# Second attention without loops, with the causal triangle added by VectorE in the row-maxima instruction instead of by matmuls

### Which function is being tuned?

```python
scores = jnp.einsum('bhqd,bhkd->bhqk', Q, K) / scale          # 16 heads of 16 channels
causal = jnp.triu(jnp.ones((l, l), bool), 1)
scores = jnp.where(causal[None, None], jnp.asarray(-1000000000.0, x.dtype), scores)
...
scores = scores * head_gates[:, :, None, None]
attn = jax.nn.softmax(scores, axis=-1)
out = jnp.einsum('bhqk,bhkd->bhqd', attn, V)
```

### What does the change do?

VectorE's reduction of each block (maximum, negated) becomes an instruction with two inputs: it adds a mask in f32 to the scores, multiplies by -1, takes the minimum over the row, and also writes the masked scores as bf16 to a scratch tile, `junk`, that nobody reads. The mask is 512 columns wide, zero except for the triangle in its last 128 columns; each block takes the last n columns of it. The four mask matmuls of a head in `scores` are gone; those in `weights` stay. VectorE waits at each head for its own signal from two heads before, so that the two halves of `junk` are free. All hardware loops of the second attention are written out, on all engines, so that indices and semaphore values become constants.

```diff
-        mask_s = sb("mask_s", [P, P], BF16)
+        mask_s = sb("mask_s", [P, SEQ])
+        junk = sb("junk", [P, 2, WIDTH], BF16)
...
-            aff(mask_s[:, :], ALU.is_ge, MASKED, 0, -1, 1).then_inc(const, 1)
+            aff(mask_s[:, SEQ - P:], ALU.is_ge, MASKED, 0, -1, 1).then_inc(const, 1)
...
-        def steps(eng, step, ch=None, marks=0):
+        def steps(step):
...
-            with eng.Fori(0, (BATCH - 4) // 2) as i:
...
-                step(2 * i + 3, 1, half=i + 1)
-                step(2 * i + 4, 0, half=i + 2)
...
-            step(BATCH - 1, 1)
+            for k in range(3, BATCH):
+                step(k, k % 2)
...
-                with pe.Fori(0, HG) as j:
+                for j in range(HG):
...
-                    with dve.Fori(0, HG - 1) as j:
+                    for j in range(HG - 1):
...
             def maxima(k, par, h):
                 first = 3 * (HEADS * (k - 1) + h)
                 to = lambda i: mneg[:, 1 - par, bass.ds(h, 1), i]
-                red = lambda i, src: V.tensor_reduce(to(i), src, AX.X, ALU.max, negate=True)
+                spot = {3: 0, 2: 512, 0: 896, 1: 1024}
+
+                def red(i, src):
+                    n = (i + 1) * P
+                    return V.tensor_tensor_reduce(junk[:, h % 2, spot[i]:spot[i] + n], src, mask_s[:, SEQ - n:], -1.0, -MASKED, ALU.add, ALU.min, to(i))
+
+                wait(dve, smax, first)
                 dve.wait_ge(s_ps, first + 1)
                 red(3, p_s[:, 0, :]).then_inc(smax, 1)
...
             def scores(k, par, h):
...
                         hi = lo + (i + 1) * P
-                        mm(p_s[:, m, lo:hi], query(i), keys(i), start=True, stop=False, skip_group_check=True)
-                        last = mm(p_s[:, m, hi - P:hi], ident_b[:, :], mask_s[:, :], start=False, stop=True, skip_group_check=True)
+                        last = mm(p_s[:, m, lo:hi], query(i), keys(i), start=True, stop=True, skip_group_check=True)
```

More of the change, by code:

```diff
@@ L1253, in steps @@
             step(2, 0, proj=True, s=True, t=True, fin=False)
-            with eng.Fori(0, (BATCH - 4) // 2) as i:
-                if ch:
-                    ch.enter(i, 2 * marks)
-                step(2 * i + 3, 1, half=i + 1)
-                step(2 * i + 4, 0, half=i + 2)
-            if ch:
-                ch.leave((BATCH - 4) // 2)
-            step(BATCH - 1, 1)
+            for k in range(3, BATCH):
+                step(k, k % 2)
             step(BATCH, 0, proj=False)
@@ L1276, in _, with step @@
                 sp.dma_start(bias3[i:i + 1, :], bpart[0:1, i, :]).then_inc(bias_in, 16)
-            def step(k, par, proj=True, s=True, t=True, fin=True, half=None):
-                if proj and not (isinstance(k, int) and k == BATCH - 1):
+            def step(k, par, proj=True, s=True, t=True, fin=True):
+                if proj and k < BATCH - 1:
                     sp.wait_ge(staged, BT * (k + 1))
@@ L1310, in _ @@
                 sp.dma_start(ks[KR:KM, par, :, :].rearrange("p h (i n) -> p (h i) n", n=P), ones_b[0:3, :].unsqueeze(1).to_broadcast([3, HEADS * BT, P])).then_inc(ones_in, 16)
-            steps(sp, step)
+            steps(step)
             sp.wait_ge(x_out, 16 * BATCH)
@@ L1348, in step @@
                 if t:
-                    with pool.Fori(0, HG) as j:
+                    for j in range(HG):
                         pool.wait_ge(va_ok, k - 1)
@@ L1361, in step @@
                     pool.tensor_tensor(vs[:, 0, :, :], va[:, 1 - par, 1, :, :], vs[:, 1, :, :], ALU.add).then_inc(vs_ok, 1)
-            steps(pool, step, ch, 3)
+            steps(step)
         @block.scalar
@@ L1431, in step @@
                 if t:
-                    with act.Fori(0, HG) as j:
+                    for j in range(HG):
                         group = HG * (k - 2) + j
@@ L1439, in step @@
                                 nc.scalar.activation(pt[:, g, lo:hi], p_t[:, :, :].rearrange("p a n -> p (a n)")[:, lo:hi], ACT.Exp).then_inc(exp_ev, 1)
-            steps(act, step)
+            steps(step)
         @block.vector
@@ L1576, in _ @@
             normalise(0)
-            steps(dve, step, ch, 5)
+            steps(step)
         @block.tensor
@@ L1626, in _, with step @@
             pe.sem_inc(ot_ok, 1)
-            def step(k, par, proj=True, s=True, t=True, fin=True, half=None):
-                half = k // 2 if half is None else half
+            def step(k, par, proj=True, s=True, t=True, fin=True):
+                half = k // 2
                 if t:
@@ L1766, in sums @@
                 last.then_inc(pv_ps, 1)
-            steps(pe, step)
+            steps(step)
 def build(nc, x, a, b, ffn, tables, out):
```

### Where does the old version spend its time?

One profiled execution on the slowest core, in us unless ns is written; L12 is line 12 of the kernel. 1 busy time (PEld: TensorE's weight loads), 2 busy tenths in 40 slices (PEclk: granted clock), 3 DMA queues, 4 the chain that ended last, 5 costly groups with the idle time before them and its releaser, 6 DMA issues. The chain is left out here.

```text
span 3237.6 us, 45295 instructions
## 1 busy us (share of the span) xinstructions
PE 2576.5 (80%) x14125; PEld 1699.4 (52%) x14125; DVE 1758.7 (54%) x3288; ACT 884.8 (27%) x1566; POOL 972.9 (30%) x542
## 2 busy tenths in 40 slices
PE   1866656644659999976599999999998867899998
PEld 1544434433546666643255555555555457566666
DVE  6499999996442222227456656665665436222221
ACT  0222222210441100101044444444444445001110
POOL 0156666663261111110342333233232016111111
PEclk6978787776659999988599999999999865899999
DMA  3000000000752332232845565655556045223331
GB/s 141 1 0 27 33 32 36 29 26 14 278 207 78 117 117 94 105 102 85 130 88 99 95 104 104 98 95 95 104 98 99 28 169 194 84 99 112 111 113 47
DMA packets 221324, 298.54 MB, mean 92 GB/s; under 512 B 20573, under 2 KB 195709, under 8 KB 218186
## 3 DMA queue, kind: packets, MB, share of 16 engines
q1 hardware_dynamic: 202122, 253.54, 31.8%
q0 software_dynamic: 12448, 32.64, 2.8%
q10 hardware_dynamic: 6688, 11.54, 1.0%
HBM read 197.09 MB, written 101.07 MB: 92 GB/s over the span
## 5 line engine op out<-in xcount | busy, mean ns | idle before, releaser
L1567 DVE TENSOR_REDUCE b_mneg<-b_p_s 128x512 f32 (+7 forms) x1024 | 430.9, 483 | 56.5 <-PE b_p_s L1741 48.9
L1439 ACT ACTIVATE b_pt<-b_p_t 128x512 f32<-128x512 f32 (+1 forms) x512 | 342.7, 704 | 316.5 <-PE b_p_t L1753 315.4
L1740 PE MATMUL b_p_s<-b_ks,b_qs 96*128 x1024 | 251.2, 312 | 23.3 <-DMA b_ks<-parts 20.0
L1752 PE MATMUL b_p_t<-b_qs,b_ks 99*128 x1024 | 238.2, 304 | 27.0 <-DVE b_xr L1529 12.1
L542 PE MATMUL a_p_c<-a_ident,a_grp 128*128 128x128 f32 x512 | 80.9, 314 | 213.5 <-DVE a_grp L440 213.5
L1079 PE MATMUL n_p_y<-n_w,n_hT 128*128 128x256 f32 x1024 | 225.0, 380 | 1.6 <-issue 0.8
L1079 PE MATMUL m_p_y<-m_w,m_hT 128*128 128x256 f32 x1024 | 225.0, 380 | 1.5 <-issue 0.8
L1070 PE MATMUL n_p_h<-n_xeT,n_w 128*128 128x512 f32 x512 | 224.0, 596 | 0.9 <-DVE n_xeT L964 0.9
L1070 PE MATMUL m_p_h<-m_xeT,m_w 128*128 128x512 f32 x512 | 224.0, 596 | 0.9 <-DVE m_xeT L964 0.9
L1079 PEld LDWEIGHTS n_p_y<-n_w,n_hT 128*128 128x128 f32 x1024 | 193.2, 190 | 31.0 <-issue 5.3
L1079 PEld LDWEIGHTS m_p_y<-m_w,m_hT 128*128 128x128 f32 x1024 | 193.2, 190 | 30.9 <-issue 5.3
(11 more groups left out here) (414 smaller groups left out, 4900.7 us busy)
## 6 DMA issues: line engine op xcount, KB each, us to landing
m_w<-in_L_ffn_w SPq DMA_DIRECT2D x32, 1024.0 KB, 8.6
n_w<-in_L_ffn_w SPq DMA_DIRECT2D x32, 1024.0 KB, 8.3
parts<-b_qp SPq DMA_DIRECT2D x16, 1536.0 KB, 6.0
b_qs<-parts SPq DMA_DIRECT2D x192, 128.0 KB, 4.5
b_ks<-parts SPq DMA_DIRECT2D x192, 128.0 KB, 7.4
rows<-m_ye ACTq DMA_DIRECT2D x16, 520.0 KB, 16.2
m_xe<-rows SPq DMA_DIRECT2D x16, 520.0 KB, 3.6
n_xe<-rows SPq DMA_DIRECT2D x16, 520.0 KB, 3.6
```

The costliest lines, as they stand in the source:

```text
L1439: nc.scalar.activation(pt[:, g, lo:hi], p_t[:, :, :].rearrange("p a n -> p (a n)")[:, lo:hi], ACT.Exp).then_inc(exp_ev, 1)
L1567: red = lambda i, src: V.tensor_reduce(to(i), src, AX.X, ALU.max, negate=True)
L1740: mm(p_s[:, m, lo:hi], query(i), keys(i), start=True, stop=False, skip_group_check=True)
L1752: mm(p_t[:, bank, lo:lo + SEQ - j * P], key(j), queries(j), start=True, stop=False, skip_group_check=True)
```

### What were the times without the change?

| what | value |
|---|---|
| median of 3 runs | 3230.7 us (3229.79 to 3235.12) |
| span of the profiled execution | 3237.6 us |
| PE busy over the span | 2576.5 us (80%) |
| DVE busy | 1758.7 us (54%) |
| ACT busy | 884.8 us (27%) |
| POOL busy | 972.9 us (30%) |
| PE busy, 2000 to 2100 us | 92.84 of 100 us, granted clock 1.00 |
| DVE busy, 2000 to 2100 us | 61.45 of 100 us |
| one group of four heads, 2022.96 to 2032.43 us | 9.47 us: PE busy 9.44, DVE 7.42, ACT 5.38 |

### What happened to the run time?

The edit saved 1.0% of the run time.

| kernel | median | runs | ratio to before |
|---|---|---|---|
| before | 3232.9 us | 4 | 1 |
| changed | 3201.7 us (3197.1 to 3203.0) | 4 | 0.9896, 95% interval 0.9882 to 0.9910 |

The kernel became faster by 1.0%, 31 us. The profiled executions differ by 38 us: 3237.6 us before, 3199.3 us after.

What follows compares the result with a forecast made beforehand. The prediction held that VectorE's maxima set the pace inside each four-head group. It summed +58 us for the new instruction and -20 for mask matmuls to +38, took off 8 for constants, and forecast 3260 us, range 3208 to 3325.

Steps and rivals of the forecast that it cites:

- +58 us for the new VectorE instruction: Second attention's row maxima: dearer instruction adds +50 us over 56 groups, some 8 us at step ends and scores-alone step.
- -20 for the mask matmuls and their gap: Removing 1024 mask matmuls in the scores saves about 0.3 us a group; -20 us enters the sum.
- -8 for constants in place of registers: At the step boundaries, constant operands take another 8 us off the forecast.
- VectorE sets the pace: 1.70 us a head.: Inside a four-head group, VectorE takes maxima almost without pause, 1.70 us a head, and so limits the group.
- 0.17 us gaps: VectorE's idle gaps between maxima inside a group; 0.17 us counted on the path that dropping mask matmuls shortens.
- three heads of maxima, 0.45 us, the sums and 1.4 us of first scores: A 9.43 us group: 5.3 us maxima, 0.45 until sums, 2.3 sums, 1.4 first weights and scores.
- 0.08 us for each of four: Estimated extra for accumulator write-out per new VectorE instruction, four a head: 2.0 us a head in place of 1.70.
- Constants for registers may give a little more.: Written-out loops turn register operands into constants; a small extra gain, taken as 8 us at step boundaries.
- -17 to -22 us: Gain from removing mask matmuls over the 56 groups with both kinds of scores, about 0.3 us a group.
- The strongest way to the other side: New VectorE instruction costs what the reduction does, 1.70 us a head: kernel takes 3210 us; faster by over 0.2%: 0.25.

### Why was the prediction wrong?

**The main cause.** The kernel became 1.0% faster because TensorE's hardware loops were written out. With those alone written out, and mask matmuls, reductions and all other loops as before, the kernel took 3200.2 us, ratio 0.9898; the whole change has 0.9896. Its profiled execution has 3,759 instructions fewer (45,295 to 41,536) and the same matmuls; what is gone are the register, address and branch instructions between them.

**The sum.** The forecast added +58 us for the new VectorE instruction, -20 for the mask matmuls and their gap, and -8 for constants in place of registers. Taken one after another the runs gave: loops written out alone, -37 us (3234.5 to 3197.2); the new instruction on top, +14 (3211.2); the mask matmuls dropped, -9 (3201.7) by the medians, or about -14 by the ratios to the kernel before (0.9939 to 0.9896). By the medians that makes -32 in place of +30. The largest miss, and the one that turned the sign, is the +58; the next is the -8.

**How it acts.** Each score bank has one copy, so TensorE and VectorE hand the banks to each other head by head. With register instructions ahead of its matmuls TensorE falls behind by about 0.1 us a head: in the kernel before, the sums begin 5.7 to 5.8 us after the group's first maxima, with TensorE's loops written out 5.46. From the sums to the next group's first maxima it is 3.69 us in both kernels. The group went from 9.47 to 9.11 us with the change, to 9.14 with TensorE's loops alone and to 9.06 with all loops and no move of the mask. A second part of the gain lies between steps, from the last sums of a step to the first maxima of the next: 29.4 to 29.8 us before, 28.85 with TensorE's loops written out. Together that is about 2 us a step, 1.2 in the four groups and 0.8 between steps. This order of events is read from the timelines; what the loops are worth is measured.

The Trainium skill, "Runtime: NRT & Kernel Launch", instruction fetch mechanics, says that a taken branch to code that isn't in the prefetched pages stalls the fetch, and that this is one reason why kernels prefer full unrolling. The trace shows no such stall at TensorE's loop branches. The 3.69 us that hold the inner loop's branch are the same without it, and of the stretches between steps those that hold the outer loop's branch are the shorter ones (29.4 against 29.8 us). Whether the waits against registers or the address arithmetic cost most was not separated.

**"VectorE sets the pace: 1.70 us a head."** This step failed. The timeline showed reductions back to back, and the forecast took the 1.70 us for VectorE's own time. The same program on VectorE took 1.65 us a head once TensorE was written out, and 1.63 with constants. A part of the 1.70, and the 0.17 us gaps with it, was lateness of TensorE; the forecast counted the gap among what the mask matmuls cost. That a group's time is three heads of maxima, 0.45 us, the sums and 1.4 us of first scores was right in form.

**"0.08 us for each of four": +0.3 us a head, +58 us.** This step failed too, and by most: 14 us in place of 58. The price of the second input was right: 418 ns for 256 columns against 413. The Trainium skill, "VectorE: DVE Perf Modes", in its section on two Vector instructions with no wait between them, says that an instruction that writes out its accumulator is two; the trace agrees, with an 82 ns read behind each. But the forecast added this read to the head's time, and the read starts together with the next instruction: a head takes 1.65 us, not 2.0. Of the 14 us, measured with written-out loops and masks kept, a part is 0.02 us a head more than the reduction (1.65 against 1.63), and a part that the group's first maxima start later behind the copy of the sums: 1.25 us from start to start, against 1.15 with reductions.

**"Constants for registers may give a little more."** The sum had 8 us for it at the step boundaries, and the loops written out alone measured 37 us. For the boundaries themselves 8 us was near: 0.8 us a step over 14 steps is an estimate of 11 us. What the sum lacked is the lateness inside the groups, 0.3 us in each of 56, which is 17 us; the rest was not followed. The trace of before didn't give this away: its idle time on "issue" ahead of the weights of the two kinds of scores, 67.7 and 68.2 us between 1500 and 2500 us, holds one stretch of 20.7 us and waits for VectorE that the profile did not name.

**"-17 to -22 us" for the mask matmuls.** Too high. Dropping them gave 9 us in written-out code by the medians, about 14 by the ratios. With TensorE in a loop the matmuls were never dropped by themselves. There the move of the mask as a whole, new instruction included, took 3235.6 us, against 3228.5 with VectorE's loops alone written out.

**The strongest way to the other side** was an instruction as cheap as the reduction, 3210 us. The instruction was nearly that cheap, but this wasn't what made the kernel faster. Dropping the mask matmuls and the new instruction nearly cancel. With its 8 us for constants added to the 20, this rival would have said 3203 us and come within 2 us of the 3201.7 measured. That would have been luck: the loops gave 37 us, not 8, and the move of the mask nothing, not 20.

### What carries over to other kernels?

Where a matmul lasts 0.1 to 0.3 us, do not price the matmuls before the loops around them: the instructions between them in a hardware loop cost this kernel 1%, as much as the whole change gained. The idle time called "issue" ahead of the weight loads isn't that price, since in a looping kernel it also holds waits whose releaser the profile doesn't name. Compare the same stretch, from one event to the next, in a kernel with TensorE's loops alone written out. An engine that looks busy back to back may be fed late in pieces too small for the records; compare its time with the same instructions in a stretch where nothing feeds it late. When a change has several parts, time the dull one, here the loops, by itself.

### What did the runs show of the hardware?

- An accumulator read of 82 ns behind a VectorE instruction started together with the next instruction, and a memset of 16 elements with a record of 0.07 us added less than 0.01 us from start to start (0.03 us for four). The length of a small record is not what it costs.
- One instruction that adds a mask from SBUF, scales, takes the minimum over the row and writes bf16 has a record within 2% of that of a plain reduction from PSUM (686 against 691 ns for 512 columns, 552 against 547 for 384, 418 against 413 for 256, 285 against 280 for 128).
- Writing the loops out let the instruction queues move 1.72 MB in place of 0.82 (q8 and q14 of the page: 1.25 and 0.47 against 0.56 and 0.26), and the groups show no stall from it: between 1635 and 2465 us all but one take 9.11 to 9.12 us. In the one that took 9.46 (2261.40 to 2270.86) VectorE began its first maxima 0.35 us late, for a reason that no row names; the kernels with all loops or TensorE's alone written out, and no move of the mask, have no such group.
- At a taken branch of TensorE's inner loop no time shows: 3.69 us from the sums to the next group's first maxima, with the loop and without it.
